# A four-layer tower for eight sequences: four passes unrolled, the two sequences of a pass run as two chains

### What does this kernel compute?

```
h = L0_tok_ref(x, ...)                               # embedding and two small MoE layers per vocabulary entry
h = h + L0_attn_ref(_layernorm(h), edge_index, ...)  # 8 heads, masked by a graph of 16384 edges, layer norm after
h = h + L0_ffn_ref(_layernorm(h), ...)               # top 6 of 64 lattice matrices, layer norm after
h = h + L1_attn_ref(_layernorm(h), ...)              # 16 query heads, 1 key head, rope, window of 128
h = h + L1_ffn_ref(_layernorm(h), ...)               # top 1 of 32 experts
h = h + L2_attn_ref(_layernorm(h), ...)              # 1 causal head from compressed q and kv
h = h + L2_ffn_ref(_layernorm(h), ...)               # top 1 of 8 experts, capacity counted over all tokens in order
h = h + L3_attn_ref(_layernorm(h), ...)              # 1 full head
h = h + L3_ffn_ref(_layernorm(h), ...)               # 4 causal heads, then top 2 of 8 gated experts
```

### What was edited?

The loop is replaced by four written-out passes. Each engine's loop body becomes a generator `chain(c)` for one sequence of each pass; chain 0 has sequences 0, 2, 4 and 6, chain 1 has 1, 3, 5 and 7. A `yield` stands ahead of each piece that begins with a wait. `weave` writes an engine's program by always taking the chain whose next piece has the lower nominal time: the time in the table `WHEN`, plus 347.5 us for each pass, plus 6 us for chain 1. The order is fixed when the program is built. Every signal has a semaphore for each chain, which counts on through all passes, so that nothing is cleared between passes. Only `carry`, the count of the capacity, links the chains. The last addition of a pass writes the output tile directly, and each sequence is stored as soon as it is there. The four rope additions of layer 1 in a pass are now all on GpSimd; before, the fourth was on VectorE. A drain of VectorE after the last attention is gone, and the explicit pipelining of TensorE's attention loop (`values` of the chain before behind the transposes of this one) is left to the table's order.

```diff
-STEP = {"L1": 0, "L2": 8, "L3": 9, "L3f": 10}
+STEP = {"L1": 1, "L2": 9, "L3": 10, "L3f": 11}
...
+LAP, STAGGER = 347.5, 6.0
+WHEN = {
+    "PE": [
+        0.8, 4.7, 12.3, 14.6, 18.9, 19.9, 25.9, 26.9, 32.5, 33.6, 34.2, 35.5, 36.2, 37.4, 38.1, 39.2, 40.0,
...
+def weave(engine, programs):
+    when = WHEN[engine]
+    passed, running = [0, 0], [0, 1]
+    for program in programs:
+        next(program)
+    while running:
+        c = min(running, key=lambda k: (k * STAGGER + passed[k] // len(when) * LAP + when[passed[k] % len(when)], k))
+        passed[c] += 1
+        if next(programs[c], "ended") == "ended":
+            running.remove(c)
...
+        class Signal:
+            def __init__(self, name, per):
+                self.of, self.per = [sem(f"{name}{c}") for c in CH], per
...
-        def close_pass(eng, i):
-            eng.drain().then_inc(ended, 1)
-            eng.wait_ge(opened, i + 1)
...
+        def counter(c, i):
+            return lambda signal, n: (signal.of[c], signal.per * i + n)
...
-            sp.wait_ge(opened, PASSES)
-            sp.dma_start(out.rearrange("(t p) d -> p t d", p=P), h_all).then_inc(stored, 16)
-            sp.wait_ge(stored, 16)
+            rows = out.rearrange("(t p) d -> p t d", p=P)
+            for s in range(SEQS):
+                sp.wait_ge(out_ready.of[s % 2], s // 2 + 1)
+                sp.dma_start(rows[:, 2 * s:2 * s + 2, :], h_all[:, 2 * s:2 * s + 2, :]).then_inc(stored, 16)
+            sp.wait_ge(stored, 16 * SEQS)
...
-            with pool.Fori(0, PASSES) as i:
-                def rsqrt(n):
-                    for c in CH:
-                        pool.wait_ge(var_ready, nth(n, c))
+            def chain(c):
+                for i in range(PASSES):
+                    nth = counter(c, i)
+                    def rsqrt(name):
+                        n = NORM[name]
+                        yield
+                        pool.wait_ge(*nth(var_ready, n + 1))
                         nc.gpsimd.tensor_tensor(rstd[c][:, 0:2], st[c][:, 2, 0:2],
                                                 half[:, 0:1].to_broadcast([P, 2]),
-                                                ALU.pow).then_inc(rstd_ready, 1)
+                                                ALU.pow).then_inc(rstd_ready.of[c], 1)
...
-                pool.wait_ge(ended, 3)
-                pool.sem_clear(loop_nums)
-                pool.nop().then_inc(opened, 1)
...
+                        yield
+                        pe.wait_ge(*nth(operands, n))
+                        scores(0)
+                        for s in range(count):
+                            if name == "L1" and s + 1 < count:
+                                yield
+                                pe.wait_ge(*nth(at_max, first + s + 1))
+                                scores(s + 1)
+                            yield
+                            pe.wait_ge(*nth(at_probs, first + s + 1))
...
+                            z.then_inc(at_turned.of[c], 1)
...
+                            yield
+                            pe.wait_ge(*nth(at_probsT, first + s + 1))
...
+            weave("PE", [chain(c) for c in CH])
...
-                    if (t, c) == (1, 1):
-                        dve.wait_ge(q_used, nth(t, c))
-                        dve.wait_ge(q_roped, nth(1, 0))
-                        v.tensor_tensor(att[c][:, t, :], att[c][:, t, :], qb[c], ALU.add).then_inc(q_roped, 1)
...
-                    v.tensor_copy(h_all[:, bass.ds(i * 4 + 2 * c, 2), :], h[c][:])
-                close_pass(dve, i)
+                    s = 2 * i + c
+                    v.tensor_tensor(h_all[:, 2 * s:2 * s + 2, :], h[c][:], tv(bank(c, 2)[:, 0:P]),
+                                    ALU.add).then_inc(out_ready.of[c], 1)
+            weave("DVE", [chain(c) for c in CH])
```

More of the change, by code:

```diff
@@ L224, in build @@
[L224 to L237, removed]
@@ new lines, in build @@
+        ao_turned, ao_ready, ao_rows = Signal("ao_turned", 2), Signal("ao_ready", 2), Signal("ao_rows", 5)
+        f1_z, f1_turned, f1_zT = [Signal("f1_" + n, 1) for n in ("z", "turned", "zT")]
+        c2_ready, c2_used = Signal("c2_ready", 2), Signal("c2_used", 2)
+        qk_rows, qk_turned, qk_ready = [Signal("qk_" + n, 3) for n in ("rows", "turned", "ready")]
+        f2_hot, f2_count, f2_maskT, f2_mask, f2_bc, f2_xm, f2_hid, f2_relu, f2_y = [
+            Signal("f2_" + n, 1) for n in ("hot", "count", "maskT_ps", "maskT", "bc", "xm", "hid", "relu", "y")]
@@ new lines, in chain @@
+                    yield from q_scales(0, 0, 4)
+                    yield from add_turned(1)
+                    yield from q_scales(1, 0, 4)
+                    yield from q_scales(0, 4, 16)
+                    yield from q_scales(1, 4, 16)
+                    for name in ("L1_ffn_pre", "L2_attn_pre", "L2_ffn_pre", "L3_attn_pre"):
+                        yield from rsqrt(name)
+                    yield
+                    pool.wait_ge(*nth(f2_y, 1))
+                    nc.gpsimd.memset(kz[c], 0.0).then_inc(kz_zeroed.of[c], 1)
@@ L357, in _ @@
+                    for name in ("L3_ffn_pre", "L3_rms1", "L3_rms2"):
+                        yield from rsqrt(name)
+            weave("POOL", [chain(c) for c in CH])
         @block.tensor
@@ L426, in _ @@
             pe.wait_ge(late, LATE)
[L428 to L443, removed]
@@ L548, in _ @@
+                    yield from project("L0_attn_out", xT, w("L0_Wo"))
+                    yield from features("L0_ffn_in", xn[c], rows_ready, 2)
+                    yield from project("L0_ffn_in", xT, wide("L0_gate"))
+                    lat = w("lattice").rearrange("p (e o) -> p e o", o=D)
+                    for x in range(17):
+                        if x < 16:
+                            yield
+                            pe.wait_ge(*nth(z_ready, x + 1))
                             if x >= 2:
-                                pe.wait_ge(zT_ready, nth(x - 2, c))
+                                pe.wait_ge(*nth(zT_ready, x - 1))
@@ L564, in _ @@
-                            last.then_inc(zsum_ready, 1)
-                for c in CH:
-                    pe.wait_ge(lattice_out, c + 1)
+                                z = mm(bank(c, 2)[r, t * P:(t + 1) * P], lat[:, k8 * 4 + q, :],
+                                       zT[y % 2][c][:, q * P:(q + 1) * P],
+                                       start=(k8 == 0 and q < 2), stop=(k8 == 7 and q >= 2))
+                            z.then_inc(zsum_ready.of[c], 1)
+                    yield
+                    pe.wait_ge(*nth(lattice_out, 1))
@@ new lines, in chain @@
+                    yield from project("L1_attn_in", xT, wide("L1_wkv"))
+                    for t in TILES:
+                        if t == 1:
+                            yield
+                            pe.wait_ge(*nth(q_used, 1))
+                        for hf in range(2):
+                            q = mm(bank(c, hf), xT[c][:, t * P:(t + 1) * P], wide("L1_wq")[:, hf * 512:(hf + 1) * 512])
+                        q.then_inc(q_proj.of[c], 1)
+                    yield
+                    pe.wait_ge(*nth(qk_rows, 1))
@@ new lines, in chain @@
+                    for t in TILES:
+                        yield
+                        pe.wait_ge(*nth(ao_ready, t + 1))
+                        for hp in range(8):
+                            q = mm(bank(c, 2)[:, t * D:(t + 1) * D], qT[c][:, hp, t * P:(t + 1) * P],
+                                   w("L1_wo")[:, hp * D:(hp + 1) * D], start=(hp == 0), stop=(hp == 7))
+                        q.then_inc(ao_rows.of[c], 1)
+                    yield from features("L1_ffn_in", xn[c], rows_ready, 4)
@@ L638, in _ @@
+                    yield from project("L1_ffn_in", xT, wide("L1_router"))
+                    for t in TILES:
+                        q = mm(bank(c, t), xT[c][:, t * P:(t + 1) * P], wide("L1_W1"))
+                    q.then_inc(q_proj.of[c], 1)
+                    yield
+                    pe.wait_ge(*nth(f1_z, 1))
                     for t in TILES:
@@ L730, in _ @@
+                    yield from features("L3_qkv_in", xc[c], rows_ready, 8)
+                    yield from project("L3_qkv_in", xT, wide("L3_wqkv"))
+                    yield
+                    pe.wait_ge(*nth(qk_rows, 3))
                     for g in range(2):
                         for t in TILES:
-                            last = turn(bank(c, 3)[:, g * T + t * P:g * T + (t + 1) * P],
-                                        kd4[c][:, g, t, :])
-                    last.then_inc(qk_turned, 1)
@@ new lines, in chain @@
+                    yield from features("L3_attn_out", att[c][:, :, 0:D], at_out, STEP["L3f"] + 1)
+                    yield from project("L3_attn_out", xT, wide("L3_wo"))
+                    yield from features("L3_moe_in", xc[c], rows_ready, 9)
+                    yield from project("L3_moe_in", xT, wide("L3_router"))
```

(195 more changed lines are left out.)

1256 lines of the change are left out of this document (517 added, 739 removed), and 29 rows, old and new, of the table WHEN.

### What did one profiled run look like?

The page is one execution under the profiler, slowest core; times in us unless marked ns, Lnnn a source line. Parts: engine busy times, 40 slices in busy tenths (PEclk is TensorE's granted clock), DMA queues, the critical chain, the costliest instruction groups (busy, mean ns, idle before and its releaser), DMA issues.

```text
span 1550.3 us, 20177 instructions
## 1 busy us (share of the span) xinstructions
PE 1209.5 (78%) x7305; PEld 931.9 (60%) x7305; DVE 833.7 (54%) x2968; ACT 543.0 (35%) x1427; POOL 161.6 (10%) x159
## 2 busy tenths in 40 slices
PE   2767879885886969877786769977797787988588
PEld 2546569653764749744665648854575665965376
DVE  5865586324355588343363668434354658632435
ACT  0012268211431439321432428520342226821143
POOL 1000140001000050000000032000100014000100
PEclk9866889865696989957687889977578689986569
DMA  6000000000000000000000000000000000000000
GB/s 168 1 1 1 1 1 1 1 1 0 1 2 1 1 0 1 1 1 0 1 1 2 2 0 1 1 0 1 1 1 2 1 1 1 1 1 1 0 1 14
DMA packets 3607, 8.39 MB, mean 5 GB/s; under 512 B 2658, under 2 KB 2979, under 8 KB 3180
## 3 DMA queue, kind: packets, MB, share of 16 engines
q1 hardware_dynamic: 3500, 7.02, 1.8%
HBM read 6.50 MB, written 0.52 MB: 5 GB/s over the span
## 4 chain that ended last, share of the span: by engine, by line
PE 65%; DVE 24%; issue 4%; POOL 3%; ACT 3%; DMA 1%; DVEq 0%; SPq 0%; POOLq 0%
PE ps L360 49%; PE ps L364 16%; POOL rstd L317 3%; DVE sm L1487 2%; ACT pr L812 2%; DVE parts L1060 1%; DVE qT L1491 1%; DVE mx L1167 1%; DVE att L1491 1%; DVE att L1280 1%; DVE qT L975 1%; DVE xn L1096 1%; DMA pack_early<-in_early 1%; DVE qT L973 1%; DVE kk L1299 1%
## 5 line engine op out<-in xcount | busy, mean ns | idle before, releaser
L360 PE MATMUL ps<-pack_late,xT 128*128 128x340 f32 (+6 forms) x608 | 200.3, 494 | 4.5 <-DVE sm L1282 4.3
L317 POOL TENSOR_TENSOR rstd<-st,half 128x2 f32<-128x2 f32 x96 | 68.4, 729 | 1232.8 <-DVE st L1067 1073.1
L360 PEld LDWEIGHTS ps<-pack_late,xT 128*128 128x128 f32 (+1 forms) x608 | 130.8, 264 | 72.5 <-issue 34.5
L812 ACT ACTIVATE pr<-zb,nb,exs 128x128 f32<-128x128 f32 (+1 forms) x256 | 136.9, 537 | 31.7 <-DVE nb L1173 31.7
L787 ACT ACTIVATE xT<-ps 64x256 f32<-64x256 f32 (+1 forms) x80 | 30.3, 378 | 333.3 <-PE ps L364 333.1
L360 PE MATMUL ps<-vv,prT 128*128 128x64 f32 x880 | 117.4, 289 | 0.0
L360 PEld LDWEIGHTS ps<-vv,prT 128*128 128x128 f32 x880 | 115.3, 210 | 0.2
L364 PE MATMUL ps<-pack_early,xn 128*64 128x128 f32 x80 | 25.4, 421 | 103.6 <-DVE xn L1096 103.1
L360 PE MATMUL ps<-kT,qT 128*128 128x128 f32 (+1 forms) x512 | 101.2, 344 | 4.6 <-DVE nb L1173 4.5
L1255 DVE TENSOR_TENSOR zb<-xn,prob 128x512 f32<-128x512 f32 x128 | 82.1, 688 | 38.8 <-PE ps L364 38.4
L364 PE MATMUL ps<-pack_early,pr 128*128 128x128 f32 x536 | 88.8, 300 | 16.5 <-ACT pr L812 13.7
(11 more groups left out here) (273 smaller groups left out, 2215.6 us busy)
## 6 DMA issues: line engine op xcount, KB each, us to landing
pack_late<-in_late SPq DMA_DIRECT2D x1, 2752.0 KB
pack_late<-in_late SPq DMA_DIRECT2D x1, 1116.5 KB
pack_early<-in_early SPq DMA_DIRECT2D x1, 704.5 KB
pack_early<-in_early SPq DMA_DIRECT2D x1, 544.0 KB
att<-in_ids SPq DMA_DIRECT2D x1, 512.0 KB
tower_out<-pack_early SPq DMA_DIRECT2D x1, 512.0 KB, 3.8
vecs<-in_vecs SPq DMA_DIRECT2D x1, 224.0 KB
pack_late<-in_late SPq DMA_DIRECT2D x1, 186.9 KB
```

The costliest lines, as they stand in the source:

```text
L317: nc.gpsimd.tensor_tensor(rstd[c][:, 0:2], st[c][:, 2, 0:2], half[:, 0:1].to_broadcast([P, 2]), ALU.pow).then_inc(rstd_ready, 1)
L360: return nc.tensor.matmul(o, l, r, start=start, stop=stop, **k)
L812: last = a(pr[c][:, x:x + wd], src, ACT.Exp, bias=nb[c][:, 2 * t + e:2 * t + e + 1], scale=scale(s, c, e, t), accum_out=rs[c][:, s % 2, 2 ...
```

### How fast was the old version?

| what | value |
|---|---|
| median time | 1547.63 us |
| profiled execution, its own time | 1552.27 us |
| its span in the profile | 1550.3 us |
| TensorE busy | 1209.5 us (78%), 7305 matmuls |
| VectorE busy | 833.7 us (54%) |
| ScalarE busy | 543.0 us (35%) |
| GpSimd busy | 161.6 us (10%) |
| mean granted TensorE clock | 0.791 of full speed |
| chain that ended last | TensorE 65%, VectorE 24%, issue 4%, GpSimd 3%, ScalarE 3% |

### What was predicted before the run?

TensorE was taken as the bound where it has work, latency between its pieces elsewhere (74 us of gaps per 362 us pass). Gains 16 + 12 + 41 less 9 give 60 us: 1548 to 1488, said as 1490 us, range 1462 to 1525.

### Did it help?

The edit cost 2.3% of the run time.

The changed kernel takes 1584.2 us, the median of four executions (1579.88 to 1586.76), against 1547.52 us for the kernel before (four executions, 1545.44 to 1549.61). The ratio is 1.0234, with a 95% interval of 1.0205 to 1.0264. It is slower by 37 us, where 1490 us were forecast.

What follows compares the result with a forecast made beforehand.

Steps and rivals of the forecast that it cites:

- The boundary of two passes: Between a pass's last addition and the next first matmul: removing the 5.5 us wait at three boundaries gives 16 us.
- the next pass's start under the last matmuls: At three pass boundaries: chain 0 may open its next pass under chain 1's last matmuls, 4 us each, 12 us.
- The normalisations: Twelve a pass, TensorE idle 2.55 us in each, 122 us in all; the lag fills a third, 41 us.
- The GpSimd addition: Layer 1's fourth rope addition moves from VectorE to GpSimd, 2343 ns each: costs at most 9 us in four passes.
- The misjudged order: An engine's queue head isn't ready and blocks the other chain's ready work: 148 us longer gaps, 1668 us; slower 0.11.
- The clock: TensorE's granted clock: denser work may hold it higher than 0.79; left in the range, with no term of its own.
- That the unrolled program itself is slower: Follow-ups' rival, whole kernel: program length, doubled semaphores and fourth GpSimd addition cost the time; first test 1584 us; no chance given.

### Why was the prediction wrong?

The main cause of the 37 us is the written order of TensorE, VectorE and ScalarE in the attention of layer 1. A fixed lag of 6 us between the chains is close to a whole step of that loop (7.8 us in the table; 6.6 us for both chains' pieces in the trace before), so equal pieces of the two chains came to stand together, and the values waited for ScalarE's copy of the transposes right in front of them. With the lag at 4 us in that loop, and 6 us elsewhere, the kernel took 1544.83 us in place of 1584.2 us, the same as the kernel before (ratio 1.0007, 0.9974 to 1.004). With a lag of 0 us elsewhere, 4 us in that loop in place of 0 us took the kernel from 1695.15 to 1643.69 us. The wait for the copy itself is 6.1 us a pass, of 10.9 us that chain 0 loses there; how the rest divides between other waits and matmuls at the lower clock was not separated.

- **The boundary of two passes** was forecast to give 16 us, and 12 us more by the next pass's start under the last matmuls. The mechanism came: the 5.5 us between a pass's last addition and the next first matmul are gone, chain 0's first matmul of the next pass starts right behind chain 1's transposes, and TensorE's wait for the first tile fell from 20.5 to 4.5 us in total. Chain 0 opens its next pass 6.7 us ahead of chain 1, under chain 1's last matmuls; what that is worth by itself was not measured.
- **The normalisations** were forecast to give 41 us by filling a third of their gaps. The base, 2.55 us for each of 48, did not hold: before the change TensorE waited for normalised rows 36 times, 4.1 us each, 149.1 us in all (`xn` alone 103.1 us). That wait fell to 85.8 us, by 63 us (`xn` by 41.4 us), so the mechanism came, and that the forecast of 41 us lay near is in part luck. Chain 0's stages that gained, up to the keys of layer 1 and in layer 3, gained 14.3 us in the second pass, 57 us if the four passes were alike, where the two terms together had 69 us.
- **The GpSimd addition** was priced at 9 us at most. The stretch with the rope takes chain 0 27.7 us in place of 25.1 us and chain 1 27.7 us in place of 27.1 us; that is 2.6 and 0.6 us a pass, 2 to 10 us in four, and the addition's part in it was not measured alone.
- **The step that failed** was to take the rest of the kernel as it was. The prediction added up the gaps that the lag would fill and left the stretches without gaps out of the sum. But the same constant wrote those anew. The attention and experts of layer 1 take chain 0 93.2 us in place of 82.3 us, layer 2 74.9 us in place of 63.6 us: 22.2 us a pass, or 89 us in four passes at that rate, more than all gains. The attention of layer 1 before was at a granted clock of 1.00 with TensorE busy 47.10 of 48.90 us: a stretch in which a new order could win at most 1.8 us. The misjudged order was named as the way to the other side, and a slower kernel given a chance of 0.11, but as waiting in general, priced at 148 us; the loop in which it happened could have been found by setting the lag beside the length of one step of each loop.
- **Layer 2** loses by the lag as well. With the lag at 0 us over layer 2 alone the kernel took 1559.32 us, 25 us less, and layer 2 took chain 0 69.7 us in place of 74.9 us, where it took 63.6 us before. In the timeline, with both chains at the same point, a chain's step and the other's make one longer run of matmuls; with the lag each chain's small steps stand alone between waits of 0.2 to 2.5 us. That this is the cause is not shown, and the lag is not all of it: with 0 us everywhere layer 2 still took 71.9 us. Nor is it settled that the granted clock accounts for it: in the second pass's stretch of layer 2's attention it is 0.57, against 0.68 before, but 0.50 with the lag at 0 us over layer 2. Together with the 4 us in the attention of layer 1 the kernel took 1561.42 us, 17 us more than with those 4 us alone; in the one execution that was traced, what chain 0 won in layer 2 (8 us a pass) it lost in the attention and experts of layer 1 (10 us). How layer 2 is to be ordered beside a lag stays open.
- **The clock** was expected to hold up if anything, because TensorE would be denser. It idles 21 us less, but the mean granted clock is 0.795 after 0.791. The time at the lower level (1.2 GHz) is as long as before, 647 us after 648 us by the mean granted clock, but more of the matmuls fall into it: counted by the matmuls' recorded times against the clock record, TensorE was busy at the lower level for 498 us, before for 432 us. At half the rate 66 us more of it are an estimated 33 us lost, out of the 51 us by which TensorE is busy longer. With 4 us in the attention of layer 1 it is 472 us. The Trainium skill, in "TensorE: Matmul & The Clock Gate", section "HAM oscillation — how this bites in real kernels", describes matmuls in short bursts between waits for transfers, where each burst begins at the lower rate. The trace agrees in that the clock was 0.59 in the attention of layer 1 just behind TensorE's wait of 2.80 us, and 1.00 there before the change, where TensorE idled only 1.8 of 48.9 us; the waits here are for ScalarE and VectorE.
- **That the unrolled program itself is slower** was the rival. With a better order in one loop the unrolled program equals the kernel before, with the unrolling, the doubled semaphores and the GpSimd addition in it, so none of these is needed to explain the 37 us. What unrolling costs or brings by itself was not measured alone: no kernel's median got under that of the kernel before, and the kernels with a lag of 0 us everywhere (1695.15 us), and with 0 us everywhere but in the attention of layer 1 (1643.69 us), were slower than the kernel before, as this rival would have them. A cost of the unrolled program that the lag makes up for is not excluded.
- **The lag is no loss as such.** With 4 us in the attention and 0 us everywhere else the kernel took 1643.69 us, 99 us more than with 4 us there and 6 us elsewhere. The lag helps where both chains would wait for the same kind of step at once (TensorE's wait for the normalised rows `xn` is 110.9 us there, 61.8 us with 6 us elsewhere), and hurts where a loop was already in a good order.

### What carries over to other kernels?

When two instruction streams are woven by a constant lag, set the lag beside the period of each loop that they pass through: here, at 6 us of a period of 7.8 us, equal pieces stood together and waited for each other, and at 4 us, about half a period, they alternated. Price a reordering also for the stretches that have no gaps, since they have little to win and much to lose, and keep the order that was written by hand there. A stretch-by-stretch comparison of a chain, by the starts of the same instructions, shows in one table what a total hides: here 14 us a pass won and 25 us lost. Where the lag changes between stretches, make the table for both chains, since what one wins the other can lose.

### What did the runs show of the hardware?

While GpSimd adds two tiles of 128 x 1024, VectorE's operations with two SBUF inputs that begin beside it stand still until it has ended. The timeline of the kernel after, GpSimd and VectorE in the rope of layer 1, and all operations of one such line of VectorE (ns min/median/max):

```profile
546.75 0.28 DVE L1292 TENSOR_TENSOR kk<-kk,kkm 128x128 f32<-128x128 f32 x1
546.91 2.34 POOL L388 TENSOR_TENSOR att<-att,sm 128x1024 f32<-128x1024 f32 x1 [4.16 <-DVE sm L1307]
547.06 2.34 DVE L1103 TENSOR_TENSOR sq<-kk 128x128 f32<-128x128 f32 x1
...
L1326 DVE TENSOR_TENSOR kd<-kk,qk_norm x16: 274/278/2343, 180.5 to 1299.0; 128x128 f32<-128x128 f32 x16
...
560.20 1.29 DVE L1316 TENSOR_SCALAR qsum<-qsum 128x16 f32<-128x16 f32 x1
```

The square of `kk`, as large as the addition in the line above it (0.28 us), takes 2.34 us, as long as the GpSimd addition that began 0.15 us ahead of it. Eight operations of the kernel after (four `sq`, four `kd`) stand so; in the kernel before it was four (`kk`, 2.45 us each). An operation with one input from PSUM, `att<-ps,pack_early`, took 1.21 us with or without an addition beside it; a small one with a single SBUF input, `qsum`, also took up to 1.29 us, 0.17 us in the median. The addition itself takes what it took before the change (2.34 us); its price on VectorE's side was in no term of the prediction. The Trainium skill, in "SBUF — State Buffer", section "Who interferes with whom", states that a VectorE instruction with two SBUF inputs contends with a GpSimd instruction that reads SBUF, and the trace agrees: 2.34 us for 0.28 us. VectorE's busy time went from 833.7 to 856.4 us with twelve instructions fewer; the eight operations are some 2.06 us longer each, 16 us together, the four before 9 us, and the rest was not separated.
